# Self attention's scores by quarters of 32 contraction rows

## The edit

The contraction is cut into quarters of 32 rows, which hold four heads each. A score product then contracts only the 32 rows of its four heads (K = 32 in place of 128) and yields 4 x 56 = 224 columns in place of 448; there are eight products per pair in place of four. The keys are spread four times in place of sixteen, for both batches in one POOL instruction of 448 elements per partition, in place of two of 896. Quarters 0 and 2 are done first (k = 0), one into each PSUM bank, then quarters 1 and 3 (k = 1). In cross attention the products stand at steps 8 and 9 (before: 9 and 11). In the expert stage they stand at steps 8 and 9 (before: 10 and 11), DVE's part at 9 and 10 (10 and 11), and what follows one step earlier than before, down to the second norm.

```diff
-VALUES_AT, KEYS_AT, ATTEND_AT, TURN_ATT_AT, WEIGH_AT = 2, (2, 5), (9, 11), (13, 15), 17
+VALUES_AT, KEYS_AT, ATTEND_AT, TAKE_ATT_AT, TURN_ATT_AT, WEIGH_AT = 2, 3, (8, 9), (10, 12), (13, 15), 17
-PROJECT_L, ROOTS_L, TURN_ROWS_L, QK_L, VALUES_L, ATTEND_L, EXP_L, TURN_ATT_L = 0, (1, 2, 2, 3), 4, 5, 6, (10, 11), 12, (13, 14)
-WEIGH_L, TURN_OUT_L, OUT_L = 16, 18, 19
+PROJECT_L, ROOTS_L, TURN_ROWS_L, QK_L, VALUES_L, ATTEND_L, TAKE_ATT_L, EXP_L, TURN_ATT_L = 0, (1, 2, 2, 3), 4, 5, 6, (8, 9), (9, 10), 11, (12, 13)
+WEIGH_L, TURN_OUT_L, OUT_L = 15, 17, 18
-ROOTS_1, SCALE_1, TURN_1, LOGITS_1, EXP_1, RANK_1, PICK_1, TURN_GATES_1 = (20, 21, 22), 22, 24, 26, 27, (27, 28), 29, 30
+ROOTS_1, SCALE_1, TURN_1, LOGITS_1, EXP_1, RANK_1, PICK_1, TURN_GATES_1 = (19, 20, 21), 21, 23, 25, 26, (26, 27), 28, 30
+GROUP, HG = 32, 4
...
-        k_heads = [kept(f"k_heads{i}", [D, HA, SQ]) for i in range(2)]
+        k_heads = kept("k_heads", [D, 2, HG, SQ])
...
-            def attend(i, c):
+            def attend(i, k):
-                if i == 0:
+                if i == 0 and k == 0:
                     pe.wait_ge(s_cast, 3)
-                pe.wait_ge(s_kh, 2 * i + 2)
-                if c:
+                if k == 0:
+                    pe.wait_ge(s_kh, i + 1)
                     pe.wait_ge(s_v_sb, i + 1)
-                nc.tensor.matmul(misc[c][0:ROWS, 0:HALF], ident_b[:], causal[:], start=True, stop=False)
+                    for c in range(2):
+                        nc.tensor.matmul(misc[c][0:ROWS, 0:HALF], ident_b[:], causal[:], start=True, stop=False)
+                else:
+                    pe.wait_ge(s_att_half, 2 * (i + 1))
                 for two in range(2):
-                    mm = nc.tensor.matmul(misc[c][ROW2 * two:ROW2 * two + SQ, 0:HALF], batch(rot[:, 1], two),
-                                          k_heads[two][:, HH * c:HH * (c + 1), :], start=False, stop=True)
-                mm.then_inc(s_att, 1)
+                    for c in range(2):
+                        rows = slice(GROUP * (2 * c + k), GROUP * (2 * c + k + 1))
+                        mm = nc.tensor.matmul(misc[c][ROW2 * two:ROW2 * two + SQ, HG * SQ * k:HG * SQ * (k + 1)],
+                                              batch(rot[rows, 1], two), k_heads[rows, two, :, :], start=False, stop=(k == 1))
+                        if two == 1:
+                            mm.then_inc((s_att_half, s_att)[k], 1)
...
-            def keys_by_head(i, two):
+            def keys_by_head(i):
                 pool.wait_ge(s_rot, i + 1)
-                nc.gpsimd.tensor_tensor(k_heads[two][:],
-                                        rot[:, 0, ROW2 * two:ROW2 * two + SQ].unsqueeze(1).to_broadcast([D, HA, SQ]),
-                                        head_sel[:].unsqueeze(2).to_broadcast([D, HA, SQ]), ALU.mult).then_inc(s_kh, 1)
+                shape = [D, 2, HG, SQ]
+                keys = rot[:, 0, :].rearrange("p (b n) -> p b n", n=ROW2)[:, :, 0:SQ]
+                nc.gpsimd.tensor_tensor(k_heads[:], keys.unsqueeze(2).to_broadcast(shape),
+                                        head_sel[:].unsqueeze(1).unsqueeze(3).to_broadcast(shape), ALU.mult).then_inc(s_kh, 1)
...
-                if n in (VALUES_L, VALUES_L + 1):
-                    keys_by_head(last, n - VALUES_L)
+                if n == VALUES_L:
+                    keys_by_head(last)
```

More of the change, by code:

```diff
@@ L114, in xattn_ffn_kernel @@
         cos_t, sin_t = kept("cos_t", [D, ROWS]), kept("sin_t", [D, ROWS])
-        head_sel = kept("head_sel", [D, HA])
+        head_sel = kept("head_sel", [D, HG])
         v_sel = kept("v_sel", [2 * SQ, D])
@@ L123, in xattn_ffn_kernel @@
         turn_a, turn_b = kept("turn_a", [D, 2, ROWS]), kept("turn_b", [D, 2, ROWS])
-        rot = kept("rot", [D, 2, ROWS])
-        k_heads = [kept(f"k_heads{i}", [D, HA, SQ]) for i in range(2)]
+        rot = kept("rot", [D, 2, 2 * ROW2])
+        k_heads = kept("k_heads", [D, 2, HG, SQ])
         causal = kept("causal", [SQ, HALF], BF16)
@@ L257, in xattn_ffn_kernel @@
         s_qk, s_rope, s_v, s_v_sb = sem("s_qk"), sem("s_rope"), sem("s_v"), sem("s_v_sb")
-        s_kh, s_att, s_att_sub, s_att_exp = sem("s_kh"), sem("s_att"), sem("s_att_sub"), sem("s_att_exp")
+        s_kh, s_att_half = sem("s_kh"), sem("s_att_half")
+        s_att, s_att_sub, s_att_exp = sem("s_att"), sem("s_att_sub"), sem("s_att_exp")
         s_attT, s_attT_sb, s_ao, s_ao_sb = sem("s_attT"), sem("s_attT_sb"), sem("s_ao"), sem("s_ao_sb")
@@ L870, in self_attention @@
                 for c in range(2):
-                    if u == ATTEND_AT[c] + 3:
+                    if u == TAKE_ATT_AT[c] + 2:
                         exponentials_a(i, c)
@@ L1353, in self_attention @@
                 for c in range(2):
-                    if u == ATTEND_AT[c] + 1:
+                    if u == TAKE_ATT_AT[c]:
                         maximum(i, c)
-                    if u == ATTEND_AT[c] + 2:
+                    if u == TAKE_ATT_AT[c] + 1:
                         subtract_max(i, c)
@@ L1481, in last_pair @@
                     place_values(i)
-                if n in ATTEND_L:
-                    maximum(i, ATTEND_L.index(n))
-                    subtract_max(i, ATTEND_L.index(n))
+                if n in TAKE_ATT_L:
+                    maximum(i, TAKE_ATT_L.index(n))
+                    subtract_max(i, TAKE_ATT_L.index(n))
                 if n == WEIGH_L:
@@ L1587, in rotated @@
                     pool.wait_ge(s_att, 2 * i)
-                nc.gpsimd.tensor_tensor(rot[:], turn_a[:], turn_b[:], ALU.add).then_inc(s_rot, 1)
-            def keys_by_head(i, two):
+                nc.gpsimd.tensor_tensor(rot[:, :, 0:ROWS], turn_a[:], turn_b[:], ALU.add).then_inc(s_rot, 1)
+            def keys_by_head(i):
                 pool.wait_ge(s_rot, i + 1)
-                nc.gpsimd.tensor_tensor(k_heads[two][:],
-                                        rot[:, 0, ROW2 * two:ROW2 * two + SQ].unsqueeze(1).to_broadcast([D, HA, SQ]),
-                                        head_sel[:].unsqueeze(2).to_broadcast([D, HA, SQ]), ALU.mult).then_inc(s_kh, 1)
+                shape = [D, 2, HG, SQ]
+                keys = rot[:, 0, :].rearrange("p (b n) -> p b n", n=ROW2)[:, :, 0:SQ]
+                nc.gpsimd.tensor_tensor(k_heads[:], keys.unsqueeze(2).to_broadcast(shape),
+                                        head_sel[:].unsqueeze(1).unsqueeze(3).to_broadcast(shape), ALU.mult).then_inc(s_kh, 1)
             def self_attention(b, u):
@@ L1606, in self_attention @@
                         rotated(i)
-                elif u in KEYS_AT:
-                    keys_by_head(i, KEYS_AT.index(u))
+                elif u == KEYS_AT:
+                    keys_by_head(i)
             def step(b):
@@ L1651, in _ @@
                 split_values(B - 1, c)
-            for u in KEYS_AT:
-                self_attention(B - 1, u)
+            self_attention(B - 1, KEYS_AT)
             def split_expert(e, k):
@@ L1712, in _constants @@
             "causal": np.tile(causal, (1, HH)).reshape(SQ, HH, SQ).astype(np.float32), "v_sel": v_sel.reshape(2 * SQ, D),
-            "head_sel": np.repeat(np.eye(HA, dtype=np.float32), DA, axis=0), "expert_sel": high_and_low,
+            "head_sel": np.tile(np.repeat(np.eye(HG, dtype=np.float32), DA, axis=0), (HA // HG, 1)), "expert_sel": high_and_low,
             "rank_tri": np.broadcast_to(np.tril(np.ones((E, E), np.float32), -1), (128, E, E)).copy(),
```

## What the kernel has to compute

```python
x = x + xattn(layernorm(x), ctx)        # 16 batches, 56 queries, 1500 context rows, 16 heads
x = x + ffn_block(layernorm(x))         # below

h = rmsnorm(x, ln1_w)
q, k = rope((h @ wq).reshape(B, S, 16, 8), (h @ wk).reshape(B, S, 8, 8))
v = (h @ wv).reshape(B, S, 8, 8)
k, v = repeat(k, 2), repeat(v, 2)                       # one key head serves two query heads
scores = einsum("bqhd,bkhd->bhqk", q, k) / sqrt(8)      # 16 heads of width 8, S = 56
ao = einsum("bhqk,bkhd->bqhd", softmax(causal(scores)), v)
x = x + ao.reshape(B, S, 128) @ wo
x = x + moe(rmsnorm(x, ln2_w))                          # 8 experts, the best two of each row
```

## The kernel as it stood

| what | before |
| --- | --- |
| measured, median of 3 | 909.44 us |
| profiled execution: its time, its span | 910.87 us, 908.7 us |
| busy share of PE, DVE, ACT, POOL | 96%, 68%, 62%, 65% |
| PE's share of the chain that ended last | 80% |
| PE busy in a stretch of cross attention, 694 to 735 us | 40.32 of 41.00 us |
| PE busy in a stretch of the last pair's chain, 784 to 798 us | 11.26 of 14.00 us |
| score products (L537): matmul instructions | 64 |
| key products on POOL (L1593, 128x896): count, shortest, median, longest | 16, 1686, 1694, 2537 ns |

### Profiler output for the unedited kernel

The page is one execution under the profiler, slowest core; times in us unless marked ns, Lnnn a source line. Parts: engine busy times, 40 slices in busy tenths (PEclk is TensorE's granted clock), DMA queues, the critical chain, the costliest instruction groups (busy, mean ns, idle before and its releaser), DMA issues.

```text
span 908.7 us, 14977 instructions
## 1 busy us (share of the span) xinstructions
PE 876.0 (96%) x5072; PEld 750.8 (83%) x5072; DVE 618.0 (68%) x1730; ACT 562.3 (62%) x1103; POOL 592.7 (65%) x524
## 2 busy tenths in 40 slices
PE   5899999999999999999999999999999999989897
PEld 5579888878888888888888888888988887868796
DVE  5766776767677677676776677667766666657454
ACT  3647674757475747565666666565756676755653
POOL 1856675866587668756885678576847673645564
PEclk9999999999999999999999999999999999999999
DMA  6241222221212121212121211121221140300000
GB/s 213 89 139 32 90 70 69 60 69 55 73 47 80 29 98 31 86 43 81 48 68 61 66 62 60 62 67 60 60 68 26 43 147 2 121 1 1 1 11 10
DMA packets 26693, 56.86 MB, mean 63 GB/s; under 512 B 3458, under 2 KB 20650, under 8 KB 26618
## 3 DMA queue, kind: packets, MB, share of 16 engines
q1 hardware_dynamic: 26618, 55.92, 19.4%
HBM read 55.45 MB, written 0.46 MB: 62 GB/s over the span
## 4 chain that ended last, share of the span: by engine, by line
PE 80%; POOL 5%; ACT 5%; issue 4%; DVE 4%; DMA 1%; SPq 0%; POOLq 0%; ACTq 0%; DVEq 0%
PE pT L439 15%; PE outT L454 7%; PE outT L456 7%; PE outT L455 7%; PE scores L426 7%; PE scores L427 7%; PE scores L428 7%; PE misc L411 3%; PE misc L466 3%; POOL bias_rows L1546 2%; PE misc L537 2%; POOL p_rows L1553 1%; ACT p_hi L805 1%; PE pT L674 1%; PE misc L556 1%
## 5 line engine op out<-in xcount | busy, mean ns | idle before, releaser
L1135 DVE TENSOR_TENSOR p_lo<-pT,p_hi 125x512 fp32r<-125x512 f32 (+1 forms) x384 | 238.2, 621 | 198.3 <-ACT p_hi L805 196.7
L805 ACT CAST p_hi<-pT 125x512 fp32r<-125x512 f32 (+1 forms) x384 | 203.0, 535 | 234.5 <-PE pT L439 234.1
L1546 POOL TENSOR_SCALAR bias_rows<-raw_mask 128x1500 bf16<-128x1500 uint8 x112 | 161.7, 1443 | 194.0 <-DVE min_part L1117 178.5
L1117 DVE CUSTOM_DVE_ANT_0 p_rows<-scores,bias_rows 128x500 f32<-128x500 f32 x336 | 224.6, 669 | 3.7 <-PE scores L428 2.5
L439 PEld LDWEIGHTS pT<-ident,p_rows 128*125 128x125 f32 x1344 | 193.4, 187 | 36.4 <-DVE p_lo L1135 15.4
L439 PE MATMUL pT<-ident,p_rows 128*125 128x128 f32 x1344 | 216.6, 277 | 4.3 <-DVE p_lo L1135 3.6
L796 ACT ACTIVATE p_rows<-p_rows,min_all 128x1500 f32<-128x1500 f32 x112 | 174.2, 1555 | 24.2 <-DVE min_all L1125 24.1
L1553 POOL TENSOR_SCALAR p_rows<-p_rows,inv 128x1500 f32<-128x1500 f32 x112 | 172.1, 1537 | 18.6 <-DVE inv L1130 10.5
L426 PE MATMUL scores<-kT_hi,q_hi 128*128 128x500 f32 x336 | 158.8, 473 | 3.1 <-DVE min_part L1117 1.6
L454 PE MATMUL outT<-p_hi,v_hi 125*128 125x512 f32 (+1 forms) x384 | 147.3, 384 | 0.0
L456 PE MATMUL outT<-p_hi,v_lo 125*128 125x512 f32 (+1 forms) x384 | 140.4, 366 | 0.0
(11 more groups left out here) (216 smaller groups left out, 1218.5 us busy)
## 6 DMA issues: line engine op xcount, KB each, us to landing
raw_mask<-in_mask SPq DMA_DIRECT2D x112, 187.5 KB, 2.3
raw_kT<-in_ctxT SPq DMA_DIRECT2D x16, 750.0 KB, 4.1
raw_v<-in_ctx SPq DMA_DIRECT2D x16, 750.0 KB
up_raw<-in_w_up SPq DMA_DIRECT2D x4, 896.0 KB, 4.9
down_raw<-in_w_down SPq DMA_DIRECT2D x4, 448.0 KB, 5.7
w_q<-in_wqT SPq DMA_DIRECT2D x2, 256.0 KB, 4.5
w_k<-in_wkT SPq DMA_DIRECT2D x2, 256.0 KB, 5.1
w_vo<-in_wvT SPq DMA_DIRECT2D x1, 512.0 KB, 3.8
```

The costliest lines, as they stand in the source:

```text
L805: nc.scalar.copy(p_hi[n % NP][:, 0:cols], pT[n % 2][0:KT, 0:cols]).then_inc(s_p_hi, 1)
L1117: nc.vector.tensor_tensor_reduce(out=p_rows[n % SLOTS][:, c * CH:(c + 1) * CH], in0=scores[g % 2][0:TR, 0:CH], in1=bias_rows[n % MASKS][:, ...
L1135: nc.vector.tensor_tensor(p_lo[n % NP][:, 0:cols], pT[n % 2][0:KT, 0:cols], p_hi[n % NP][:, 0:cols], ALU.subtract).then_inc(s_p_lo, 1)
L1546: nc.gpsimd.tensor_scalar(bias_rows[n % MASKS][:], raw_mask[n % RAW_MASKS][:], -BIG, BIG, ALU.mult, ALU.add) \
```

## Forecast, written ahead of the run

TensorE, busy 96% of the span, was taken to set the time. Savings of 5.5 us over seven cross-attention pairs and 3 us in the last pair summed to 8.5 us, giving 901 us, range 896 to 906.5 us.

## Timing with the edit

The kernel now needs 1.2% less time.

| | before | after |
| --- | --- | --- |
| measured, median of 4 | 909.88 us (909.01 to 911.81) | 899.66 us (897.76 to 900.12) |
| ratio | | 0.9881, 95% interval 0.9859 to 0.9903 |
| span of the profiled execution | 908.7 us | 897.2 us |
| score matmul instructions | 64 | 128 |
| key products on POOL: count, median | 16, 1694 ns | 8, 934 ns |

A forecast was written before the change was run, and what follows sets the result against it.

The forecast's parts named there:

- 5.5 us from cross attention: Cross attention, seven pairs: each pair's products on TensorE take 0.8 us less, 5.5 us in all.
- 3 us from the last pair: Last pair: 2 us of key wait, 1.6 us of clock and 0.8 us of scores, less 1 us for later waits.
- PE sets the time, so what is taken from it per pair comes off the end: Cross attention: TensorE is busy 40.32 of 41.00 us where a pair is woven in, so its savings shorten the span.
- Products at different rows overlap, so a pair's products take 1.6 us in place of 2.46: Cross attention: eight score instructions take about five slots of 0.11 us; with causal products 1.6 us a pair, not 2.46.
- POOL's lighter key product is mostly off the path: Key products on POOL: it loses 2.5 us of work a pair, mostly off the path.
- In the last pair about 0.8 us of PE's wait for the keys stays: Last pair: one key product of 0.9 to 1.2 us leaves about 0.8 of 2.75 us idle, a gain of 2 us.
- The clock does not drop there: Last pair, after the key wait: TensorE no longer runs at half clock, a gain of 1.6 us.
- Later waits of that chain cost 1 us more: Last pair, later in its chain: waits take 1 us off the gain.
- The alternative that nothing overlaps, 912 us: Scores: no overlap, 0.126 us weight load each, sixteen take 2.1 us not 1.8, last pair's waits only move; slower, chance 0.04.

## Looking back

### Why the prediction was right, and where its sizes were off

The forecast was 901 us, by 5.5 us from cross attention and 3 us from the last pair; the kernel came to 899.66 us from 909.88. Its terms add up to a little more than it wrote: 2.46 less 1.6 us is 0.86 us a pair, 6.0 us over seven pairs, and the last pair's terms leave 3.4 us.

- *PE sets the time, so what is taken from it per pair comes off the end.* Right. PE's products for a pair's scores fell by 0.87 us, and pairs are 0.82 us closer (92.31 us apart in place of 93.13).
- *Products at different rows overlap, so a pair's products take 1.6 us in place of 2.46.* Right: 1.59 us. This overlap is the main cause of the gain: of the 5.7 us that seven pairs gave, it makes 5.0. With all eight products put at the same 32 rows, and nothing else changed, a group of eight instructions took 0.90 us in place of 0.53, pairs stood 93.02 us apart (0.71 us more), and the kernel took 903.26 us; that is 3.6 us more than the changed kernel's median, in runs that spread over 6.5 us, so the 5.0 us rest on the profile. The Trainium skill, "TensorE: Matmul & The Clock Gate", section Why this matters for your kernels, says the same of a lone product of 32 rows: it takes as long as one of 128, and the gain is concurrency; the run at equal rows agrees, 0.113 us for 224 columns being half of the 0.225 us that 448 columns took over 128 rows. The remainder of the 5.7 us goes with the two causal products, which stand together and take 0.52 us in place of 0.66.
- *POOL's lighter key product is mostly off the path.* Right in cross attention: with the key product made three times the pairs stayed 92.31 us apart.
- *In the last pair about 0.8 us of PE's wait for the keys stays.* Mis-sized: 1.56 us stayed. The key product there took 1.78 us, not 0.9 to 1.2 us, while the other seven took about 0.93 us; these 0.85 us are the miss. The kernel before had a sign of it: the last pair's two key products took 2.54 and 2.13 us, the others about 1.69. DVE's splitting of expert weights, 1.65 us with both inputs in SBUF, ran beside the first 0.99 us of the product; beside the first pair's product of 0.93 us DVE was at work too, but with one input in PSUM. The Trainium skill, "GPSIMD Engine Reference", section Specifications, says that POOL shares its SBUF interfaces with VectorE and contends with its instructions that have two SBUF inputs; the splitting of expert weights beside this product is one, so the rows agree, but no run here took that neighbour away.
- *The clock does not drop there.* Wrong in the profiled execution: the granted clock was 0.54 to 0.57 from 789.2 to 793 us. So this stretch gave 2.1 us, not the 4.4 us of the sum (2 for the wait, 1.6 for the clock, 0.8 for the products). The clock fell behind this wait in three of the four profiled kernels that have it; in the one where it did not, the same stretch of the program took 1.47 us less.
- *Later waits of that chain cost 1 us more.* Wrong in sign, and the largest miss. PE had waited 2.65 us for the gates at 848.39 us, followed by 3.5 us at a granted clock of 0.51; with the routing a step earlier and the turn of the gates left at its step, DVE's gates are ready in time, and that stretch gained 3.6 us. Putting the routing alone back brought a wait of 2.63 us and 901.78 us. That two misses of opposite sign left the last pair's gain nearer the forecast of 3 us than its terms were is luck: it is 6.3 us between the profiled executions, and 4.5 us by the medians.
- *The alternative that nothing overlaps, 912 us.* Its price was too high: without overlap the small products took 0.113 us each and not 0.126, so that sixteen took 1.80 us, as much as the eight instructions of before, and the rest of the change kept the kernel at 903.26 us.

The step up of the last pair is not a cause by itself: with its whole chain put a step later the kernel took 898.96 us, because the wait for the keys went when the wait for the gates came. That the keys are in time there, with the scores still a step earlier than before the change, comes by the traces from POOL's one key product of 1.78 us in place of two that took 6.58 us from the start of the first to the end of the second.

What stays open is how the 4.5 us that are left of the 10.2 divide between waits and clock over the executions without a trace, and why the same wait was followed by half clock in some executions and not in others.

### What to carry to other kernels

When a product's useful contraction is a quarter of the rows, put the quarters at different rows and into different banks, and issue them in turn: the columns streamed stay the same, but eight instructions took 0.53 us, and 0.90 at equal rows. (That different banks are needed is not shown; no run here put the quarters into one bank.) When a chain is moved by a step, list every wait of the engine that sets the time to the very end of the span, and price the two or three that the move touches; a single lump for "later waits" hid 3.6 us here. A wait on such an engine should be priced twice, without and with a stretch of half clock behind it, some 1.5 us here.

### What was not expected of the hardware

Equal idle times of PE were not followed by equal clocks. After 2.63 to 2.65 us of waiting for the gates the granted clock was 0.51 and 0.50 in two kernels and 1.00 in a third; after 1.6 us of waiting for keys it was 0.54 in the changed kernel and 1.00 in the one with extra key products. One such stretch cost about 1.5 us, as much as the smaller terms of the sum: with the same wait for the keys, the part of the program around it took 19.84 us where the clock fell and 18.37 us where it did not. A stretch can also be longer: in the kernel with all score products at the same rows, the profiled execution ran from 794 to 803 us at 0.50. Its executions spread from 901.45 to 907.94 us, with a mean granted clock of 0.998 in the fastest and 0.992 and 0.994 in the two slowest.
